# Second layer norm of a one-core transformer layer: root, norms, stores and loads of the tail reordered

## The chip, the cores and the metric

One core of a Trainium2 chip runs the whole layer. The metric is device microseconds (us) of one execution. The core has five engines that run their own instruction streams and meet by semaphores: TensorE (PE), VectorE (DVE), ScalarE (ACT), GpSimd (POOL) and SyncE (SP), which here only issues DMA transfers.

## The reference

The input is 16 sequences of 512 tokens with 256 features. A linear attention block (16 heads) and a mixture of experts (8 experts, two chosen per token, 128 slots per expert in each of 8 groups of 1024 tokens) each end in a residual and a layer norm. What the change touches is the last line only:

```
x = layernorm(x + attention(x))
x = layernorm(x + ffn(x))

layernorm(x): m = mean(x); v = var(x); (x - m) / sqrt(v + eps)
ffn(x): h = gelu(expert_in @ wi); expert_out = h @ wo
        out = einsum("gech,gtec->gth", expert_out, combine)
```

## The kernel before

The attention runs first, over 64 tiles of 128 tokens. Its normed result x1 goes to a DRAM tensor `sums`, and each token's row is scattered to the slots of its two experts. Then come 16 expert blocks: eight experts times two halves of the groups (groups 0 to 3, groups 4 to 7; the order is such that the last four blocks are, by half, first, first, second, second). A block has 512 rows. Its first phase is the hidden layer in eight pieces f = 0..7: PE forms a piece (six products, L757 to L759, because each fp32 operand is split in a high and a low part), ACT takes the gelu (`gelu`, L690), DVE splits the result (`split_hidden`, L1209 and L1211). PSUM and the buffer `hid` both have two turns, so piece f of PE waits for the gelu of f - 2, and the gelu of f waits for the split of f - 2. The second phase is the output in four groups j = 0..3: PE, then ACT weights it by the router's probability (`weighted`, L698), then POOL adds the rows into `sums` by an indirect DMA with addition (`add_rows`, L557), one per group.

The second norm works on eight groups of 1024 tokens, 1 MB each, in tiles `x2_rows[0..7]` of 128 partitions by 8 tokens by 256 features (group 5 lies in `x1g`, groups 6 and 7 in the raw weight buffers). For each group, SP loads it (`load_sums`, L423, after all of its additions have landed), DVE takes the statistics (`statistics`, L1265, 8 instructions), a mean and a variance (`variance`, L89 to L97, 7 small instructions) and the inverse root by Newton steps (`inverse_root`, L104 to L112, 10 small instructions, each waiting for the one ahead), and a shift for ACT (L1276). The norm itself is one instruction per token column, 8 per group: on ACT (L705) for the groups in `ACT_NORMS` = (2, 3, 4, 5, 6), on DVE (L1270) for groups 0, 1 and 7. SP stores the group (`store`, L427) once all 8 are counted on `x2_done[g]`.

The first half's additions end after block 13, so groups 0 to 3 are loaded during block 14, and DVE takes their statistics and variance behind its own work for that block. In block 15 (the last) DVE does `expert_block` first and then the root (`second_norm`); ACT's share of the first half (groups 2 and 3) stands after each `weighted` of the last block, 4 tiles each. After that DVE treats groups 4 and 5 together, then 6 and 7: statistics, variance, root, norms.

SP has one queue and executes its list in order: loads 0 to 3, load 4, store 0, load 5, store 1, loads 6 and 7, stores 2 to 7. Each waits for its own semaphore, and everything behind it waits too.

Of the kernel before, what the change touches and what calls it, by code (L numbers as in the profile page):

```python
# [26 lines left out]
G = SEQS // SPG  # L27
TPG = SPG * TPS
# [9 lines left out]
BLK_G = 4  # L38
BLKS = G // BLK_G
HALF_G = G // 2  # L40
ACT_NORMS = (2, 3, 4, 5, 6)
EMPTY_DMAS = SLOTS // (BLK_G * CAP) + 1
PIECES = 4
BLOCKS = E * BLKS
# [35 lines left out]
def norm_tiles(m, name, n):  # L80
    return NormTiles(m.sb(name + "_stats", [P, n, 6]),
                     [m.sb(f"{name}_{x}", [P, n]) for x in ("mean", "ve", "rstd", "diff", "tmp")])


def variance(dve, ln, norm):

    even, odd = norm.stats[:, :, 1:3], norm.stats[:, :, 4:6]
    ln.wait()
    ln.step(dve.tensor_tensor(norm.mean[:, :], even[:, :, 0], odd[:, :, 0], ALU.add))  # L89
    ln.step(dve.tensor_tensor(norm.diff[:, :], even[:, :, 0], odd[:, :, 0], ALU.subtract))  # L90
    ln.step(dve.tensor_tensor(norm.tmp[:, :], even[:, :, 1], odd[:, :, 1], ALU.add))
    ln.wait()
    ln.step(dve.tensor_scalar(norm.mean[:, :], norm.mean[:, :], 0.5, None, ALU.mult))
    ln.step(dve.scalar_tensor_tensor(norm.diff[:, :], norm.diff[:, :], 0.25, norm.diff[:, :], ALU.mult, ALU.mult))
    ln.step(dve.tensor_scalar(norm.tmp[:, :], norm.tmp[:, :], 1.0 / D, EPS, ALU.mult, ALU.add))
    ln.wait()
    ln.step(dve.tensor_tensor(norm.ve[:, :], norm.tmp[:, :], norm.diff[:, :], ALU.add))  # L97
# [43 lines left out]
def layer(nc, ctx, X, Wq, Wk, Wv, Wo, w_router, w1, w2, out):  # L141
# [39 lines left out]
    norm2 = norm_tiles(m, "n2", HALF_G * TPG)  # L181
# [91 lines left out]
    x2_done = [m.sem(f"x2_done{g}") for g in range(G)]  # L273
# [23 lines left out]
    def norm2_cols(g, n=1):  # L297

        return slice(g % HALF_G * TPG, (g % HALF_G + n) * TPG)

    def last_pair(n):

        return isinstance(n, int) and n >= BLOCKS - 4
# [22 lines left out]
    def _(sp):  # L326
# [94 lines left out]
        def load_sums(g):  # L421
            sp.wait_ge(added[g], 16 * E)
            sp.dma_start(x2_rows[g], group_rows[g]).then_inc(x2_ld[g], 16)  # L423

        def store(g):
            sp.wait_ge(x2_done[g], TPG)
            sp.dma_start(out_rows[g], x2_rows[g]).then_inc(out_st, 16)  # L427
# [1 line left out]
        for g in range(HALF_G):  # L429
            load_sums(g)  # L430

        load_sums(4)
        store(0)
        load_sums(5)
        store(1)
        load_sums(6)
        load_sums(7)
        for g in range(2, G):
            store(g)
        sp.wait_ge(out_st, 16 * G)  # L440
        for p in range(SPG):
# [133 lines left out]
    def _(act):  # L575
# [100 lines left out]
        def split_hi(ld, raw, hi, e, i, done):  # L676


            act.wait_ge(ld, 16 * (e + 1))
            act.activation(piece(hi, i), piece(raw, i), ACT.Copy).then_inc(done, 1)  # L680

        def rows_hi(n):
            for k in range(KD):
                act.wait_ge(in_ps, KD * n + k + 1)
                act.activation(inT_hi[:, k, :], bR[k], ACT.Copy).then_inc(in_hi, 1)

        def gelu(n, f):
            act.wait_ge(hid_ps, FT * n + f + 1)
            act.wait_ge(hid_done, FT * n + f + 1)
            act.activation(hid[f % 2][:, :], bH[f % 2], ACT.Gelu_apprx_tanh).then_inc(gelu_done, 1)  # L690

        def weighted(n, k, j):

            if j == 0:

                act.wait_ge(to_done, 2 * (n + 1))
            act.wait_ge(out_ps, BLK_G * n + j + 1)
            act.activation(y[k % 2][:, j, :], bO[j % 2][:, 0:D], ACT.Copy,  # L698
                           scale=weight[k % 2][:, j:j + 1]).then_inc(y_done, 1)

        def norm_rows(g, tiles):
            act.wait_ge(shift2_done, max(1, g // 2))
            for t in tiles:
                col = norm2_cols(g).start + t
                act.activation(x2_rows[g][:, t, :], x2_rows[g][:, t, :], ACT.Identity,  # L705
                               bias=norm2_shift[:, col:col + 1], scale=norm2.rstd[:, col:col + 1]).then_inc(x2_done[g], 1)

        def expert_block(n, k, e, last=False):

            for f in range(FT):  # L710
                gelu(n, f)
            if not last:
                rows_hi(n + 1)
            for j in range(BLK_G):
                weighted(n, k, j)
                if last:

                    for g in ACT_NORMS:
                        if g < HALF_G:
                            norm_rows(g, range(2 * j, 2 * j + 2))  # L720
                if k == 0:
                    split_hi(w2_ld, w2_raw, w2_hi[1], e + 1, j, w2_hi_done)
                if k == 2 and not last_pair(n):
                    split_hi(w1_ld, w1_raw, w1_hi[0], e + 2, j, w1_hi_done)
                if k == 3 and not last_pair(n):
                    split_hi(w2_ld, w2_raw, w2_hi[0], e + 2, j, w2_hi_done)
                    split_hi(w1_ld, w1_raw, w1_hi[1], e + 3, j, w1_hi_done)
# [17 lines left out]
        for k in range(1, 4):  # L745
            expert_block(BLOCKS - 4 + k, k, E - 2, last=(k == 3))


        for g in range(HALF_G, G):
            if g in ACT_NORMS:  # L750
                norm_rows(g, range(TPG))


    @block.tensor
# [242 lines left out]
    def _(dve):  # L997
# [195 lines left out]
        def slot_tokens(n, k, e, loads):  # L1193

            dve.wait_ge(rows_ld[k % 2], 16 * loads)
            if not (isinstance(n, int) and n < 2):
                dve.wait_ge(added_seen, BLK_G * (n - 1))
            dve.tensor_copy(to[k % 2][:, :], rows[k % 2][:, :, TOKEN]).then_inc(to_done, 1)
            dve.tensor_copy(weight[k % 2][:, :], rows[k % 2][:, :, PROBS + e] if isinstance(e, int) else
                            rows[k % 2][:, :, bass.ds(e + PROBS, 1)].rearrange("p j o -> p (j o)")).then_inc(to_done, 1)  # L1200

        def rows_lo(n):
            for k in range(KD):
                dve.wait_ge(in_hi, KD * n + k + 1)
                dve.tensor_tensor(inT_lo[:, k, :], bR[k], f32(inT_hi[:, k, :]), ALU.subtract).then_inc(in_lo, 1)

        def split_hidden(n, f):
            dve.wait_ge(gelu_done, FT * n + f + 3)
            dve.tensor_copy(hid_hi[:, f, :], hid[f % 2][:, :]).then_inc(hid_hi_done, 1)  # L1209
            dve.wait_ge(hid_hi_done, FT * n + f + 1)  # L1210
            dve.tensor_tensor(hid_lo[:, f, :], hid[f % 2][:, :], f32(hid_hi[:, f, :]), ALU.subtract).then_inc(hid_done, 1)  # L1211
# [13 lines left out]
        def expert_block(n, k, e, next_e, loads):  # L1225

            for f in range(FT):
                split_hidden(n, f)
            if next_e is not None:
                rows_lo(n + 1)  # L1230
                slot_tokens(n + 1, k + 1, next_e, loads)
            if not last_pair(n):
                split_weights(k, e)
# [28 lines left out]
        def statistics(g, ln2):  # L1262
            dve.wait_ge(x2_ld[g], 16)
            for t in range(TPG):
                ln2.step(dve.bn_stats(norm2.stats[:, norm2_cols(g).start + t, :], x2_rows[g][:, t, :]))  # L1265

        def norm_rows(g):
            for t in range(TPG):
                col = norm2_cols(g).start + t
                dve.tensor_scalar(x2_rows[g][:, t, :], x2_rows[g][:, t, :], norm2.mean[:, col:col + 1],  # L1270
                                  norm2.rstd[:, col:col + 1], ALU.subtract, ALU.mult).then_inc(x2_done[g], 1)

        def second_norm(part, cols, groups):

            inverse_root(dve, ln2, part)
            dve.scalar_tensor_tensor(norm2_shift[:, cols], part.mean[:, :], -1.0, part.rstd[:, :],  # L1276
                                     ALU.mult, ALU.mult).then_inc(shift2_done, 1)
            for g in groups:
                if g not in ACT_NORMS:
                    norm_rows(g)  # L1280

        expert_block(BLOCKS - 3, 1, E - 2, E - 2, E)
        expert_block(BLOCKS - 2, 2, E - 2, E - 1, E)
# [1 line left out]
        for g in range(HALF_G):  # L1285
            statistics(g, ln2)
        variance(dve, ln2, norm2)
        expert_block(BLOCKS - 1, 3, E - 2, None, None)
        second_norm(norm2, slice(0, HALF_G * TPG), range(HALF_G))
        for g in range(HALF_G, G, 2):  # L1290

            for h in ACT_NORMS:
                if h % HALF_G in (g % HALF_G, g % HALF_G + 1) and h < HALF_G:
                    dve.wait_ge(x2_done[h], TPG)
            part = norm2.part(norm2_cols(g, 2))
            statistics(g, ln2)
            statistics(g + 1, ln2)
            variance(dve, ln2, part)
            second_norm(part, norm2_cols(g, 2), (g, g + 1))

# [21 lines left out]
```

## Time and profile before

| what | us |
|---|---|
| median of 3 runs | 936.46 |
| the runs | 931.0, 936.46, 936.72 |
| the profiled execution, its own time | 931.63 |
| its span in the trace | 929.7 |

The span runs from the first to the last instruction; 1.9 us of the profiled execution's time lie around it. The trace has one row per instruction or merged run of instructions: start, duration, engine, line, operation, output <- input. SPq is SP's queue: a DMA row there is the issue, not the transfer.

### The profile page before, as it was taken

Reading aid. Unit: us, or ns where it says so; the run is one execution under the profiler, and the core shown is the slowest. Engines: PE = TensorE matmul, PEld = TensorE weight load, DVE = VectorE, ACT = ScalarE, POOL = GpSimd, SP = SyncE. Lnnn points to the kernel's source line nnn. Section 1 sums busy time; section 2 is a strip of 40 time slices with the busy share of each in tenths; the row PEclk is TensorE's granted clock in tenths of the full one; section 3 lists DMA queues with packets and bytes.
Section 4 is the critical chain, followed back from the end, with each engine's and each line's share of the span. In section 5 each row is a group of like instructions: output and inputs, shape, how many; then the busy total and the mean of one; then the engine's idle time right before and its main releaser. Section 6 shows DMA issues by size and latency. Waiting matters only on the chain. (4 is left out here: it accounts for less than half of the span.)

```text
span 929.7 us, 23368 instructions
## 1 busy us (share of the span) xinstructions
PE 847.0 (91%) x9232; PEld 733.0 (79%) x9232; DVE 585.5 (63%) x1398; ACT 377.5 (41%) x987; POOL 316.1 (34%) x335
## 2 busy tenths in 40 slices
PE   6999999999999999999968939999999999999930
PEld 5888888888888888888845839998999899999930
DVE  2566777768777687776757714565456545654955
ACT  3343434434344343443413413444344434543345
POOL 3331072350723507234173363333233323332220
PEclk9999999999999999999997979999999999999975
DMA  9912022220222202222032153453235423327189
GB/s 307 332 49 69 26 91 74 89 98 28 87 74 91 96 29 87 74 90 75 25 121 89 50 152 80 93 145 88 43 92 137 92 47 92 92 47 204 24 234 331
DMA packets 86335, 96.26 MB, mean 104 GB/s; under 512 B 7038, under 2 KB 82084, under 8 KB 86256
## 3 DMA queue, kind: packets, MB, share of 16 engines
q1 hardware_dynamic: 70896, 77.74, 25.5%
q0 software_dynamic: 15360, 17.35, 10.1%
q8 instruction: 64, 1.05, 0.5%
q14 instruction: 15, 0.12, 0.0%
HBM read 51.91 MB, written 52.04 MB: 112 GB/s over the span
## 5 line engine op out<-in xcount | busy, mean ns | idle before, releaser
L557 POOL DMA_INDIRECT sums<-y,to x64 | 111.3, 1739 | 237.5 <-ACT y L698 213.4
L1030 DVE TENSOR_TENSOR s_sb<-bS,cmask 128x1024 f32<-128x1024 f32 x128 | 150.6, 1217 | 27.4 <-PE bS L818 27.2
L493 POOL DMA_INDIRECT slots<-x1g,idx_g x128 | 126.1, 985 | 69.6 <-issue 36.2
L690 ACT ACTIVATE hid<-bS 128x512 f32<-128x512 f32 x128 | 76.1, 598 | 99.3 <-PE bS L759 90.0
L757 PE MATMUL bS<-inT_hi,w_lo 128*128 128x512 f32 x256 | 102.9, 402 | 6.6 <-ACT hid L690 6.6
L584 ACT ACTIVATE q_exp<-bQ,parity 128x256 f32<-128x256 f32 x128 | 53.7, 471 | 133.7 <-PE bQ L759 133.7
L758 PE MATMUL bS<-inT_lo,w_hi 128*128 128x512 f32 x256 | 101.7, 397 | 0.0
L759 PE MATMUL bS<-inT_hi,w_hi 128*128 128x512 f32 x256 | 101.6, 397 | 0.0
L1209 DVE CAST hid_hi<-hid 128x512 fp32r<-128x512 f32 x128 | 56.4, 441 | 69.9 <-ACT hid L690 68.7
L1211 DVE TENSOR_TENSOR hid_lo<-hid,hid_hi 128x512 fp32r<-128x512 f32 x128 | 89.0, 695 | 4.4
L857 PE MATMUL bV<-wo,yT 128*128 128x264 f32 x256 | 74.9, 416 | 7.4 <-DVE r L1039 1.1
L1191 DVE TENSOR_TENSOR w_lo<-w_raw,w_hi 128x512 fp32r<-128x512 f32 x52 | 34.6, 690 | 69.6 <-ACT w_hi L680 69.6
L818 PE MATMUL bS<-q_exp,kT 32*128 32x256 f32 x1024 | 73.4, 400 | 1.4 <-ACT kT L600 0.7
L757 PE MATMUL bQ<-xT_hi,wq_lo 128*128 128x128 f32 x256 | 74.2, 290 | 0.0
L757 PE MATMUL bY<-w_hi,hid_lo 128*128 128x256 f32 x256 | 73.8, 288 | 0.0
L758 PE MATMUL bY<-w_lo,hid_hi 128*128 128x256 f32 x256 | 72.4, 283 | 0.0
L759 PE MATMUL bY<-w_hi,hid_hi 128*128 128x256 f32 x256 | 72.4, 283 | 0.0
L757 PE MATMUL bQ<-w_hi,hid_lo 128*128 128x256 f32 x256 | 72.4, 283 | 0.0
L759 PE MATMUL bQ<-w_hi,hid_hi 128*128 128x256 f32 x256 | 72.3, 282 | 0.0
L758 PE MATMUL bQ<-w_lo,hid_hi 128*128 128x256 f32 x256 | 72.3, 282 | 0.0
L758 PE MATMUL bQ<-xT_lo,wq_hi 128*128 128x128 f32 x256 | 70.9, 277 | 0.0
L759 PE MATMUL bQ<-xT_hi,wq_hi 128*128 128x128 f32 x256 | 70.9, 277 | 0.0
(158 smaller groups left out, 2035.4 us busy)
## 6 DMA issues: line engine op xcount, KB each, us to landing
slots<-rows SPq DMA_DIRECT2D x16, 544.0 KB, 9.4
rows<-slots SPq DMA_DIRECT2D x16, 544.0 KB, 5.7
x_sb<-in_L_attn_X SPq DMA_DIRECT2D x16, 512.0 KB, 4.4
w_raw<-in_L_ffn_wi SPq DMA_DIRECT2D x8, 1024.0 KB, 7.6
w_raw<-in_L_ffn_wo SPq DMA_DIRECT2D x8, 1024.0 KB, 5.9
sums<-x1g SPq DMA_DIRECT2D x16, 512.0 KB, 2.9
xin<-in_L_attn_X SPq DMA_DIRECT2D x15, 512.0 KB, 4.6
x<-sums SPq DMA_DIRECT2D x5, 1024.0 KB, 7.0
```

Source lines behind the costliest of these rows:

```text
L493: pool.indirect_dma_start(slots, bass.IndirectOffsetOnAxis(ap=idx_g[:, j:j + 1], axis=0), x1g[:, half * TPS + t, :], None, bounds_check=la ...
L557: pool.indirect_dma_start(sums, bass.IndirectOffsetOnAxis(ap=to[k % 2][:, j:j + 1], axis=0), y[k % 2][:, j, :], None, compute_op=ALU.add). ...
L584: act.activation(q_exp[:, :, j, :], bQ[:, 0:D].rearrange("p (h q) -> p h q", h=KD), ACT.Copy, scale=parity[:, j:j + 1])
L690: act.activation(hid[f % 2][:, :], bH[f % 2], ACT.Gelu_apprx_tanh).then_inc(gelu_done, 1)
L757: pe.matmul(o, w_lo, y_hi, start=first, stop=False)
L758: pe.matmul(o, w_hi, y_lo, start=False, stop=False)
L759: return pe.matmul(o, w_hi, y_hi, start=False, stop=last)
L818: ins = pe.matmul(bS[i // 2][:, i % 2, h * D:(h + 1) * D], kT[strip, h, :], q_exp[strip, h, :, :], start=True, stop=True)
L857: ins = pe.matmul(bV[:, 0:D + E], yT[:, h, :], wo[:, h, :], start=(h == 0), stop=(h == KD - 1))
L1030: dve.tensor_tensor(s_sb[r % 2][:, 2 * half:2 * half + 2, :, :, :].rearrange("p i h j q -> p (i h j) q"), bS[half][:, :, :].rearrange("p i ...
L1209: dve.tensor_copy(hid_hi[:, f, :], hid[f % 2][:, :]).then_inc(hid_hi_done, 1)
L1211: dve.tensor_tensor(hid_lo[:, f, :], hid[f % 2][:, :], f32(hid_hi[:, f, :]), ALU.subtract).then_inc(hid_done, 1)
```

## The change

- The root of the first half (`second_root`) is taken by DVE before `expert_block` of the last block, right behind the variance.
- Group 0 is normed by ACT, one tile behind each of the eight gelus of the last block. Groups 1 and 2 are normed by ACT, two tiles of each behind each `weighted` (before: groups 2 and 3). Group 3 is normed by DVE behind its last `split_hidden` (before: groups 0 and 1).
- Groups 4 to 7 are split between the two engines: tiles 0 to 3 of each on ACT, 4 to 7 on DVE (before: groups 4, 5, 6 on ACT, 7 on DVE). DVE norms its tiles of groups 4 and 5 ahead of the statistics of 6 and 7.
- SP issues stores 0, 1, 3, 2 and then loads 4, 5, 6, 7 and stores 4 to 7.

```diff
-ACT_NORMS = (2, 3, 4, 5, 6)
+ACT_TILES = TPG // 2
@@ sync
-        load_sums(4)
-        store(0)
-        load_sums(5)
-        store(1)
-        load_sums(6)
-        load_sums(7)
-        for g in range(2, G):
+        for g in (0, 1, 3, 2):
+            store(g)
+        for g in range(HALF_G, G):
+            load_sums(g)
+        for g in range(HALF_G, G):
             store(g)
@@ scalar, expert_block
             for f in range(FT):
                 gelu(n, f)
+                if last:
+                    norm_rows(0, (f,))
...
             for j in range(BLK_G):
                 weighted(n, k, j)
                 if last:
-                    for g in ACT_NORMS:
-                        if g < HALF_G:
-                            norm_rows(g, range(2 * j, 2 * j + 2))
+                    for g in (1, 2):
+                        norm_rows(g, range(2 * j, 2 * j + 2))
...
         for g in range(HALF_G, G):
-            if g in ACT_NORMS:
-                norm_rows(g, range(TPG))
+            norm_rows(g, range(ACT_TILES))
@@ vector
-        def norm_rows(g):
-            for t in range(TPG):
+        def norm_rows(g, tiles):
+            for t in tiles:
...
-        def second_norm(part, cols, groups):
+        def second_root(part, cols):
             inverse_root(dve, ln2, part)
             dve.scalar_tensor_tensor(norm2_shift[:, cols], part.mean[:, :], -1.0, part.rstd[:, :],
                                      ALU.mult, ALU.mult).then_inc(shift2_done, 1)
-            for g in groups:
-                if g not in ACT_NORMS:
-                    norm_rows(g)
...
         variance(dve, ln2, norm2)
+        second_root(norm2, slice(0, HALF_G * TPG))
         expert_block(BLOCKS - 1, 3, E - 2, None, None)
-        second_norm(norm2, slice(0, HALF_G * TPG), range(HALF_G))
+        norm_rows(HALF_G - 1, range(TPG))
         for g in range(HALF_G, G, 2):
-            for h in ACT_NORMS:
-                if h % HALF_G in (g % HALF_G, g % HALF_G + 1) and h < HALF_G:
-                    dve.wait_ge(x2_done[h], TPG)
+            for h in (g - HALF_G, g - HALF_G + 1):
+                dve.wait_ge(x2_done[h], TPG)
             part = norm2.part(norm2_cols(g, 2))
             statistics(g, ln2)
             statistics(g + 1, ln2)
             variance(dve, ln2, part)
-            second_norm(part, norm2_cols(g, 2), (g, g + 1))
+            second_root(part, norm2_cols(g, 2))
+            norm_rows(g, range(ACT_TILES, TPG))
+            norm_rows(g + 1, range(ACT_TILES, TPG))
```

## Rows read from the trace of the kernel before

**Rows 1.** The page: busy time of each engine over the whole span

```profile
PE 847.0 (91%) x9232; PEld 733.0 (79%) x9232; DVE 585.5 (63%) x1398; ACT 377.5 (41%) x987; POOL 316.1 (34%) x335
```

**Rows 2.** Chain that ended last, from 880 us: start, duration, what

```profile
892.44 10.56 DMA x1g<-sums
903.02 2.72 DVE n_stats L1265 x8
...
908.96 5.41 DVE n_stats L1265 x16
...
918.77 2.95 ACT w_raw L705 x6
```

**Rows 3.** Timeline of SP's queue, 860 to 930 us: issues of loads and stores

```profile
888.77 0.37 SPq L423 DMA_DIRECT2D x<-sums  x1
889.19 0.59 SPq L427 DMA_DIRECT2D out<-x  x1
892.44 0.37 SPq L423 DMA_DIRECT2D x1g<-sums  x1
892.85 4.10 SPq L427 DMA_DIRECT2D out<-x  x1
...
921.75 1.00 SPq L427 DMA_DIRECT2D out<-w_raw  x2
```

**Rows 4.** Waits of SP, 880 to 930 us: total, times, longest

```profile
SPq L137 <- DMA out<-w_raw: 6.3, 1, 6.3
```

**Rows 5.** Timeline of ACT, last block and tail

```profile
870.41 0.60 ACT L690 ACTIVATE hid<-bS 128x512 f32<-128x512 f32 x1 [0.91 <-PE bS L759]
871.77 0.60 ACT L690 ACTIVATE hid<-bS 128x512 f32<-128x512 f32 x1 [0.76 <-PE bS L759]
...
884.11 2.08 ACT L705 ACTIVATE x<-x,norm_shift,n_rstd 128x256 f32<-128x256 f32 x4 [0.76 <-DVE norm_shift L1276]
...
891.82 2.06 ACT L705 ACTIVATE x<-x,norm_shift,n_rstd 128x256 f32<-128x256 f32 x4
...
917.68 4.04 ACT L705 ACTIVATE w_raw<-w_raw,norm_shift,n_rstd 128x256 f32<-128x256 f32 x8 [0.65 <-DVE norm_shift L1276]
```

**Rows 6.** Timeline of DVE, last block and tail

```profile
871.51 0.42 DVE L1209 CAST hid_hi<-hid 128x512 fp32r<-128x512 f32 x1
...
881.63 0.17 DVE L104 TENSOR_SCALAR n_rstd<-n_ve 128x32 int32<-128x32 int32 x1
...
883.88 0.19 DVE L1276 SCALAR_TENSOR_TENSOR norm_shift<-n_mean,n_rstd 128x32 f32<-128x32 f32 x1
883.99 5.33 DVE L1270 TENSOR_SCALAR x<-x,n_mean,n_rstd 128x256 f32<-128x256 f32 x16
...
917.56 2.67 DVE L1270 TENSOR_SCALAR w_raw<-w_raw,n_mean,n_rstd 128x256 f32<-128x256 f32 x8
```

**Rows 7.** Timeline of PE: two stalls on a gelu, and the last block

```profile
501.64 0.62 PE L757 MATMUL bS<-inT_hi,w_lo 128*128 128x512 f32 x1 [2.77 <-ACT hid L690]
...
527.38 0.50 PE L757 MATMUL bS<-inT_hi,w_lo 128*128 128x512 f32 x1 [1.80 <-ACT hid L690]
...
872.93 0.39 PE L757 MATMUL bS<-inT_hi,w_lo 128*128 128x512 f32 x1
```

**Rows 8.** Windows: length, busy (count) by engine, PE's granted clock, DMA share, GB/s

```profile
889.50:903.00 13.50, 1.91 (x16) 1.70 (x15) 2.71 (x8) 3.94 (x9) 3.09 (x2) 0.68 1.05 294
...
912.00:918.00 6.00, 0.00 (x0) 0.00 (x0) 5.52 (x28) 5.35 (x12) 0.00 (x0) 0.50 1.09 386
918.00:921.70 3.70, 0.00 (x0) 0.00 (x0) 2.23 (x7) 3.70 (x8) 0.00 (x0) 0.50 0.96 340
...
501.60:508.70 7.10, 6.15 (x14) 4.35 (x15) 5.74 (x17) 1.62 (x3) 0.00 (x0) 0.52 0.00 0
...
527.40:531.00 3.60, 3.60 (x16) 2.99 (x17) 3.39 (x6) 1.58 (x3) 2.85 (x3) 1.00 0.17 57
```

**Rows 9.** DMA queues, 855 to 930 us: packets, MB, share of 16 engines

```profile
q0 software_dynamic: 1152, 1.05, 11.7%
```

## The prediction

> **What bounds the kernel now.** The page's first line says that PE is busy for 91% of the span [rows 1]; that is true of the attention and the experts, and the change leaves both alone but for the last block. So the next view is the chain that ended last, read from 880 us on. The reader is to see that from 892.4 us no PE row is in it: it goes through the load of group 5 (10.56 us, landing at 903.0), the statistics of group 5, the statistics of groups 6 and 7, and ACT's norms of group 6, which end at 918.77 + 2.95 = 921.72 [rows 2]. The timeline of SP's queue says why group 5 lands so late: its load was issued at 892.44, behind load 4 (888.77) and store 0 (889.19) [rows 3]. Behind ACT's last norm, stores 6 and 7 are issued together at 921.75, SP waits 6.3 us for them, and the span ends at 929.7 [rows 3, 4].
>
> So the end is: load 5 landed (T5 = 903.0), 18.7 us of DVE and ACT, 8.0 us of last stores and closing. From T5 to the last root DVE has no gap: statistics of 5, a root, statistics of 6 and 7, a root. Whatever moves T5, or is put on DVE behind it, moves the end by as much, as long as loads 6 and 7 are in time.
>
> **The root ahead of the last block.** The root and shift run from 881.63 to 884.07, so 2.44 us [rows 6]. Placed behind the variance they take DVE from about 871.6 to 874.1; the first split of the last block, begun at 871.51 before, waits until then. ACT has a worse wait: its list now holds norm (0, 0) right behind gelu 0 (870.41 to 871.01), that norm waits for the shift, and gelu 1 is queued behind it. Four norms take 2.08 us, so each some 0.5 us [rows 5]: the norm starts at 874.1, gelu 1 at 874.6 instead of 871.77, ending at 875.2. PE's piece 3 began at 872.93 [rows 7] and needs gelu 1: it begins at 875.25, 2.3 us late. After that a gelu (0.6) and a norm (0.5) fit in PE's period of 1.36 (870.41 to 871.77), so PE stays 2.3 us late, and with it the outputs and POOL's additions. What hid the root before was the output phase, in which DVE had no other work; at its new place nothing hides it. In return group 0 is normed by 883.3 and store 0 can go then instead of at 889.2, into an idle queue.
>
> Bounds of this step: at least 1.8 (the root also starts early enough that only DVE's split is late), at most 2.8 (the longest stall of this kind in the trace); I take 2.3.
>
> **The norms in the last block and the store order.** ACT has the same eight norms behind `weighted`, so they still end with the last block: the last four ran from 891.82 to 893.88 [rows 5], group 1's two are done after half of them, at 892.9, and 2.3 later that is 895.2. DVE's 8 norms of group 3 (2.67 us) are done near 887, but store 3 stands behind store 1 in SP's list. So stores 1, 3 and 2 are issued from 895.2 to 896.5, and load 4, which was issued at 888.77 before, stands behind them all, then load 5. Its additions have long landed; only the order holds it.
>
> How long until load 5 lands? Before, the first data of load 4 moved at 889.5, 0.7 us after its issue. From there to 903.0 the queue moved 294 GB/s x 13.5 us = 3.97 MB [rows 8]: load 4, store 0 and load 5 are 3.15 MB, two or three additions some 0.3 to 0.4, and about 0.45 MB is store 1, which stood behind. Now five transfers, 5.24 MB, have to pass from 895.9. A clean stretch with stores alone moved 386 GB/s [rows 8]: 13.6 us. One addition (group 7's) still falls in; eight took 11.7% of 75 us [rows 9], so 1.1 us each. The same 0.45 MB of overtaking costs 1.2 us. Sum 15.9: T5 = 911.8 instead of 903.0, +8.8. With no overtaking and no addition it is 909.5 (+6.5); with the slow start of the window before (its average of 294 GB/s for all) some 913.4 (+10.4).
>
> The Trainium skill, "DMA: Bandwidth & Descriptors" (Specifications), gives an HBM limit per core of about 358 GB/s; the row here shows 386 on one core. By the page the five transfers would take an estimated 14.6 us, and the sum would be 1.0 higher; the row decides. The same page ("Queues, rings and completion order") says that a queue's descriptors are consumed in ring order on each engine, while the completions of the engines need not be in that order. That speaks against putting loads that the end waits for behind stores that nothing waits for; the trace agrees, with 0.45 MB of the transfer behind moved before load 5 was complete.
>
> **The split of groups 4 to 7.** DVE's share of groups 4 and 5 (8 instructions, 2.67 us by the last row [rows 6]) now stands between the first root and the statistics of 6 and 7: +2.7 on the chain. Before, DVE did nothing there. Loads 6 and 7 are due 2.7 and 5.4 us after load 5; DVE wants them 8.6 and 11.3 after it, so they are no bound. ACT's 8 norms of groups 4 and 5 take 4.0 and run beside DVE. At the end ACT still has 8 norms (4 of group 6, 4 of group 7) in 4.04 us [rows 5], so the last store is ready no sooner after the root. But group 6 is ready after 2.1 instead of 4.04, so the last 2 MB begin 1.9 us sooner. Before, the pair took 6.3 us from its issue [rows 4], which is the queue's time for 2 MB, so this gives back 1.9 (bounds: 0, if store 7 alone needs the pair's 6.3 from its own issue; 2.0). DVE's new waits on groups 0 to 3 are met by 896.2, when ACT ends its list of the last block, long before DVE comes to them.
>
> **Sum.** T5 +8.8, DVE's norms +2.7, last stores -1.9: +9.6 us. On the profiled execution (931.63) that is 941.2; the median shown is 4.8 higher than that execution, and on it the sum gives 946.0, +1.0%. The bounds of the terms put this case at +6.7 (a stall of 1.8, load 5 at 909.5 less that 0.5, 2.0 back) to +13.6 (2.8, 913.4 and 0.5 more, nothing back).
>
> **Rivals.**
>
> *PE's clock falls in the new stall (slower still).* Where PE waited 2.77 us for a gelu, at 501.64, its granted clock was 0.52 over the next 7.1 us, the lower of its two levels, 1.2 GHz; where it waited 1.80 us, at 527.38, it stayed at 1.00 over the next 3.6 [rows 7, 8]. The new stall is about 2.15 by the same reading, nearer to the second. If it falls, 14 matmuls go at some 0.425 us instead of 0.23: with the same 7 us, 2.8 us lost, passed on through the outputs to store 1: +12.4, 948.9. Chance 0.2.
>
> *The queue's bytes set the end, not DVE (not slower).* From 903 to 918 the queue has no idle time, at 386 GB/s [rows 8]. If the end is the queue's total, store 0 goes early for nothing and 11 transfers are left from 895.9: 11.5 MB at 386 GB/s is 29.9, with one addition 31.0, so the last lands at 926.9 against 928.05 before: -1.1, 935.3. This decides if the DVE and ACT work behind load 5 (now 21.4 us) is covered by transfers that still have to go. For it speaks the saturated stretch; against it that the queue ran down to 340 GB/s before the last pair, which waited for ACT [rows 3, 8], and that load 5 has six transfers behind it, 16 us. Chance 0.12.
>
> *Faster.* It needs load 5 earlier than before, so stores 1 to 3 out of the queue by 888.8; ACT's list keeps group 1 until 892.9 even without the stall [rows 5]. For a surprise 0.03.
>
> ScalarE could also need another function table for the norm between gelus; the rows of ACT show the norm (L705) right after the block's gelus and copies with no load of a table between, so I give it no case of its own.
>
> **How the numbers follow.** Forecast case 0.65, clock 0.2, bytes 0.12, surprise 0.03. A measurement of this kernel tells about 1% from no change, 9.4 us; the forecast's +9.6 lies on that line, so its 0.65 is divided into 0.34 above and 0.31 below. The clock case is above (0.2), the bytes case below it (0.1, with 0.02 for faster). Slower by over 1%: 0.54; within: 0.41; faster: 0.05. Likeliest time 946.0. The range: from 938 (931.6 + 6.5, since half of the executions shown lie near 931) to 951 (936.5 + 13.6 and a little); the bytes case is left out.
>
> **What would show it.** In the profile of the changed kernel: the root near 871.6 to 874.1 and gelu 1 near 874.6; a stall of PE of about 2.15 us ahead of piece 3, with the clock at 1.00 behind it (or 0.5, the first rival); store 0 issued near 883 and stores 1, 3, 2 near 895 to 896.5; load 5 landing near 912 and DVE idle until then; 2.7 us of norms between the first root and the statistics of group 6; store 6 some 2 us ahead of store 7. It is wrong if load 5 lands near 903, if store 1 goes before 890, or if the span ends more than 10 us after the last norm.

## The result, and the profile after

| | before | changed |
|---|---|---|
| median of 7 runs, us | 932.32 | 943.89 |
| lowest to highest | 931.0 to 936.72 | 941.4 to 946.84 |
| profiled execution: own time, span | 931.63, 929.7 | 946.53, 944.6 |

The ratio is 1.0113, 95% interval [1.0083, 1.0142]: slower by some 10.5 us, where +9.6 was forecast. The two profiled spans differ by more, 14.9. Part of that is no cost of the change: the last block's first gelu begins at 872.66 instead of 870.41, and all code ahead of it is the same. Over all the profiled executions of this study that start lay between 868.84 and 874.51. So spans are compared from this gelu on. From it to the end of the span it was 59.3 us before (929.7 - 870.41) and is 71.9 now: +12.6.

Lines of kernel.py shift by a few in each version: in the changed kernel the gelu is L688, ACT's norm L703, PE's pieces L754 to L756, DVE's statistics L1262, its norm L1267 and the shift L1273.

The chain that ended last, changed kernel, from 897 us on (start, duration, what), answers to [rows 2]:

```profile
898.19 0.99 ACT x L703 x2
899.20 0.38 SPq L427
899.62 0.58 SPq L427
900.25 1.41 SPq L427
901.70 3.44 SPq L423
905.19 12.23 DMA x1g<-sums
917.44 2.72 DVE n_stats L1262 x8
...
923.36 1.38 DVE x L1267 x4
924.74 1.29 DVE x1g L1267 x4
926.03 5.25 DVE n_stats L1262 x16
...
935.68 2.95 ACT w_raw L703 x6
```

Before, the chain entered the load of group 5 from an addition that had just landed. Now it enters from ACT's last two norms of group 1, through the issues of three stores and of load 4, to the same load. That is the order of SP's list made visible. Behind the load stand DVE's norms of groups 4 and 5, which were not on the chain before.

SP's queue, changed kernel, answers to [rows 3]; the first row merges store 0, issued at 887.32, with stores 1, 3 and 2:

```profile
887.32 14.34 SPq L427 DMA_DIRECT2D out<-x  x4
901.70 3.44 SPq L423 DMA_DIRECT2D x<-sums  x1
905.19 3.19 SPq L423 DMA_DIRECT2D x1g<-sums  x1
```

PE, DVE and ACT at the start of the last block, changed kernel, three timelines that answer to [rows 5 to 7]:

```profile
877.50 0.53 PE L754 MATMUL bS<-inT_hi,w_lo 128*128 128x512 f32 x1 [2.15 <-ACT hid L688]
```

```profile
873.88 0.18 DVE L104 TENSOR_SCALAR n_rstd<-n_ve 128x32 int32<-128x32 int32 x1
...
876.14 0.19 DVE L1273 SCALAR_TENSOR_TENSOR norm_shift<-n_mean,n_rstd 128x32 f32<-128x32 f32 x1
```

```profile
872.66 0.60 ACT L688 ACTIVATE hid<-bS 128x512 f32<-128x512 f32 x1 [0.91 <-PE bS L756]
876.36 0.60 ACT L703 ACTIVATE x<-x,norm_shift,n_rstd 128x256 f32<-128x256 f32 x1 [3.10 <-DVE norm_shift L1273]
876.87 0.58 ACT L688 ACTIVATE hid<-bS 128x512 f32<-128x512 f32 x1
```

ACT sits idle for 3.10 us between gelu 0 and gelu 1, waiting for the shift with the first norm of group 0, and PE waits 2.15 us for that gelu. What follows is in the windows of the changed kernel (PE's granted clock is the third number from the end, then DMA share and GB/s), which answer to [rows 8]:

```profile
878.00:881.00 3.00, 3.00 (x9) 2.33 (x8) 1.84 (x4) 1.72 (x4) 0.00 (x0) 0.50 0.00 0
881.00:885.00 4.00, 4.00 (x19) 3.28 (x18) 2.91 (x6) 2.60 (x6) 0.00 (x0) 0.97 0.00 0
...
899.90:907.00 7.10, 0.00 (x0) 0.00 (x0) 0.00 (x0) 0.25 (x1) 0.63 (x1) 0.63 1.02 306
907.00:909.00 2.00, 0.00 (x0) 0.00 (x0) 0.00 (x0) 0.00 (x0) 0.00 (x0) 0.50 1.09 382
909.00:911.00 2.00, 0.00 (x0) 0.00 (x0) 0.00 (x0) 0.00 (x0) 0.00 (x0) 0.50 0.95 196
911.00:917.40 6.40, 0.00 (x0) 0.00 (x0) 2.71 (x8) 0.00 (x0) 0.00 (x0) 0.50 1.09 368
899.90:917.40 17.50, 0.00 (x0) 0.00 (x0) 2.71 (x8) 0.25 (x1) 0.63 (x1) 0.55 1.04 325
```

In this execution the clock fell to 0.50, 1.2 GHz, from 878 to 881. And the queue moved 325 GB/s from the first data of store 1 to the landing of load 5, not 386. It was slow in two places: 306 GB/s up to 907.0, when group 7's addition landed, 8.0 us behind its start on POOL (898.99), and 196 GB/s from 909 to 911.

### The profile page after: what moved, and what is told of

Read it like the earlier page. It is cut to its first block and busy times, and to the rows that moved or that the text cites. A ratio compares the mean times of both kernels' runs of the same rounds, so it can differ in the third digit from the quotient of the medians.

```text
span 944.6 us, 23369 instructions
## 1 busy us (share of the span) xinstructions
PE 851.4 (90%) x9232; PEld 736.8 (78%) x9232; DVE 585.8 (62%) x1398; ACT 377.4 (40%) x987; POOL 315.5 (33%) x335
## 5 line engine op out<-in xcount | busy, mean ns | idle before, releaser
L688 ACT ACTIVATE hid<-bS 128x512 f32<-128x512 f32 x128 | 76.1, 598 | 96.9 <-PE bS L756 87.7
L754 PE MATMUL bS<-inT_hi,w_lo 128*128 128x512 f32 x256 | 103.6, 405 | 8.7 <-ACT hid L688 8.7
L756 PE MATMUL bS<-inT_hi,w_hi 128*128 128x512 f32 x256 | 102.4, 400 | 0.0
L1188 DVE TENSOR_TENSOR w_lo<-w_raw,w_hi 128x512 fp32r<-128x512 f32 x52 | 34.7, 690 | 69.6 <-ACT w_hi L678 69.6
L754 PE MATMUL bY<-w_hi,hid_lo 128*128 128x256 f32 x256 | 74.5, 291 | 0.0
L754 PE MATMUL bQ<-xT_hi,wq_lo 128*128 128x128 f32 x256 | 74.3, 290 | 0.0
L756 PE MATMUL bY<-w_hi,hid_hi 128*128 128x256 f32 x256 | 73.2, 286 | 0.0
L754 PE MATMUL bQ<-w_hi,hid_lo 128*128 128x256 f32 x256 | 72.5, 283 | 0.0
L756 PE MATMUL bQ<-w_hi,hid_hi 128*128 128x256 f32 x256 | 72.4, 283 | 0.0
L756 PE MATMUL bQ<-xT_hi,wq_hi 128*128 128x128 f32 x256 | 70.9, 277 | 0.0
```

What stands on the lines that cost most here:

```text
L754: pe.matmul(o, w_lo, y_hi, start=first, stop=False)
L756: return pe.matmul(o, w_hi, y_hi, start=False, stop=last)
```

## The experiments

Every experiment is split at the same marks: the first gelu of the last block (G), the start of group 5's statistics (T5, load 5 landed), the last norm, the end of the span. The spans between the marks, in us, from the start and end times in the timelines of each profiled execution; "hidden" is from the first gelu of the last block to the start of the eighth:

| kernel | hidden | G to T5 | T5 to last norm | last norm to end | G to end | ratio [95%] |
|---|---|---|---|---|---|---|
| before | 9.5 | 32.6 | 18.7 | 8.0 | 59.3 | |
| changed | 13.6 | 44.8 | 21.2 | 6.0 | 71.9 | 1.0113 [1.0083, 1.0142] |
| e1_loads_first | 12.0 | 31.8 | 21.2 | 6.8 | 59.8 | 1.001 [0.9985, 1.0034] |
| e2_act_4_5 | 12.0 | 43.2 | 18.6 | 6.3 | 68.1 | 1.0132 [1.0113, 1.0152] |
| e3_late_norms | 11.3 | 42.5 | 21.2 | 6.0 | 69.7 | 1.0143 [1.0121, 1.0164] |
| e4_before_stores_first | 9.5 | 39.6 | 18.6 | 8.0 | 66.2 | 1.0102 [1.0069, 1.0135] |
| e5_halved_last_groups | 9.5 | 32.3 | 18.9 | 6.4 | 57.6 | 0.997 [0.9949, 0.9991] |
| e6_spread_root | 9.8 | 34.7 | 18.6 | 6.4 | 59.7 | 1.0024 [1.0002, 1.0046] |
| e7_three_tiles_on_act | 9.8 | 34.6 | 17.8 | 7.2 | 59.6 | 1.001 [0.9986, 1.0035] |
| e8_loads_4_5_first | 9.5 | 28.2 | 19.6 | 9.2 | 56.9 | 0.9988 [0.9964, 1.0013] |
| e9_one_store_early | 9.8 | 30.3 | 19.6 | 6.4 | 56.3 | 0.9969 [0.9949, 0.999] |
| e10_changed_again | 13.6 | 44.8 | 21.2 | 6.0 | 72.0 | 1.0122 [1.0084, 1.0161] |

**e1_loads_first.** One edit to the changed kernel:

```diff
-        for g in (0, 1, 3, 2):
-            store(g)
+        store(0)
         for g in range(HALF_G, G):
             load_sums(g)
-        for g in range(HALF_G, G):
+        for g in (1, 3, 2, 4, 5, 6, 7):
             store(g)
```

> The changed kernel with one edit: SP issues store 0, then loads 4 to 7, then stores 1, 3, 2 and the rest. Theory (the store order delays load 5): load 5 lands some 11 us after the issue of load 4, as before the change less store 0, so near 906 where the profile of the changed kernel has 917.4; everything behind it follows, about -11 us against the changed kernel, ratio to the kernel before near 1.000. Rival (the stall of PE and DVE's added norms are the cost, the queue's order is hidden): at most -3 us, ratio 1.008 or more. Rival (the queue's bytes set the end): the last store lands where it did, within 2 us of the changed kernel.

SP's queue in e1:

```profile
887.59 0.38 SPq L427 DMA_DIRECT2D out<-x  x1
895.24 0.37 SPq L423 DMA_DIRECT2D x<-sums  x1
897.35 0.37 SPq L423 DMA_DIRECT2D x1g<-sums  x1
```

Load 5 landed at 906.3, 31.8 us behind G, and the time went back to that of the kernel before: 1.001. The early root, its 2.15 us stall and DVE's added norms are all still in this kernel. So the order of the stores and loads is what makes the change slow. The +0.5 in G to end does not mean that the rest is free: stall, norms and last stores come to 2.4 + 2.5 - 1.2 = +3.7. But e1's list is also better than that of the kernel before, in which store 0 stood between loads 4 and 5; here it goes earlier, into an idle queue, and load 5 lands 0.8 us sooner behind G than before, in spite of the stall. These 3.2 us pay for most of the rest. The rival by which the stall and the norms are the cost is out, and so is the one by which the queue's bytes set the end of the changed kernel.

**e2_act_4_5.** The changed kernel with the norms of groups 4 and 5 on ACT alone:

```diff
-            norm_rows(g, range(ACT_TILES))
+            norm_rows(g, range(TPG if g < G - 2 else ACT_TILES))
...
-            norm_rows(g, range(ACT_TILES, TPG))
-            norm_rows(g + 1, range(ACT_TILES, TPG))
+            if g == G - 2:
+                norm_rows(g, range(ACT_TILES, TPG))
+                norm_rows(g + 1, range(ACT_TILES, TPG))
```

> The changed kernel with one edit: groups 4 and 5 are normed by ACT alone, as before the change; 6 and 7 stay halved. Theory (DVE's 8 norms stand on the chain): the statistics of group 6 begin right behind the first root of the tail, -2.7 us from load 5's landing to the last root; ratio near 1.0085. Rival (something else, a load or ACT's longer list, takes their place): the gap from load 5's landing to ACT's last norm stays near 21.2 us.

From T5 to the last norm it is 18.6 instead of 21.2, -2.6: DVE's eight norms were on the chain at full price. The end took 0.3 of it back. The measured ratio, 1.0132, does not show the gain; its interval overlaps that of the changed kernel, which was timed in another session, so only the trace decides here.

**e3_late_norms.** Group 0's norms begin behind gelu 2:

```diff
-                if last:
-                    norm_rows(0, (f,))
+                if last and f > 1:
+                    norm_rows(0, (f - 2,) if f < FT - 1 else range(f - 2, FT))
```

> The changed kernel with one edit: group 0's norms on ACT begin behind gelu 2 instead of gelu 0 (the last three behind gelu 7), so that ACT never waits for the root with a gelu queued behind. The root stays early. Theory (ACT's wait makes most of the stall, DVE's late splits the rest): PE's stall goes from 2.15 to about 1.3 us and moves from piece 3 to piece 4, and the granted clock stays at 1.00 behind it: -0.8 us, or -2.6 against an execution in which the clock fell. Rival (the root on DVE alone makes the stall): it stays at 2 us or more. Rival (the fall of the clock has nothing to do with the length of this stall): the clock falls here too.

PE and ACT in e3, two timelines:

```profile
874.31 0.50 PE L754 MATMUL bS<-inT_hi,w_lo 128*128 128x512 f32 x1 [1.43 <-ACT hid L688]
```

```profile
873.66 0.60 ACT L688 ACTIVATE hid<-bS 128x512 f32<-128x512 f32 x1 [2.86 <-DVE hid_lo L1208]
```

The stall is 1.43, expected 1.3, and gelu 2 now waits for DVE's first split, not for a norm. The hidden phase is 11.3 long, 0.7 less than in e2, and the granted clock was 1.00 from 873 to 880. Both parts of the stall are as supposed: ACT's queued norm 0.7, the root ahead of the splits the rest. The time (1.0143) does not resolve 0.7 us.

**e4_before_stores_first.** The kernel before with the new order and nothing else:

```diff
-        load_sums(4)
-        store(0)
-        load_sums(5)
-        store(1)
-        load_sums(6)
-        load_sums(7)
-        for g in range(2, G):
-            store(g)
+        for g in range(HALF_G):
+            store(g)
+        for g in range(HALF_G, G):
+            load_sums(g)
+        for g in range(HALF_G, G):
+            store(g)
```

> The kernel before with one edit: SP issues stores 0 to 3 and then loads 4 to 7. No early root, no new split of the norms. Theory: store 3 can go at 893.9, load 4 right behind it, with only stores 2 and 3 still in the queue; load 5 lands near 908.5 instead of 903.0, +5.5 us, ratio 1.006. Rival (the order alone costs nothing): ratio 1.000, load 5 near 903. Rival (the whole cost of the change is the order): +9 us or more.

T5 came 7.0 us later (39.6 against 32.6) and the end 6.9. Direction and mechanism are as expected, the size is 1.5 too small, by nearly the same amount as in the prediction. The ratio, 1.0102, is more than 6.9 us of trace would give, but its interval takes that in. Here, too, the queue slows down about where it turns from stores to loads: 215 GB/s from 902 to 904. The window of 899.90 to 917.40 above has the explanation for the changed kernel: 325 GB/s over 17.5 us is 5.69 MB, 0.13 less than the five transfers, the addition and the overtaking that the prediction counted (5.24, 0.13 and 0.45), so the bytes were not too few; the rate was too high.

**e5_halved_last_groups.** The kernel before with groups 6 and 7 halved, SP's order and groups 0 to 5 as they were:

```diff
@@ scalar
-            if g in ACT_NORMS:
-                norm_rows(g, range(TPG))
+            norm_rows(g, range(TPG if g < G - 2 else TPG // 2))
@@ vector
-                if g not in ACT_NORMS:
+                if g < 2:
                     norm_rows(g)
+                elif g >= G - 2:
+                    norm_rows(g, range(TPG // 2, TPG))
```

> The kernel before with one edit: groups 6 and 7 are each halved between ACT (tiles 0 to 3) and DVE (4 to 7); groups 0 to 5 and SP's order stay. Theory (the last two stores begin 2 us sooner and take the queue's time for 2 MB): from ACT's last norm to the end of the span 6.0 to 6.3 us instead of 8.0, -1.9 us in all, ratio 0.998. Rival (the last store sets the end by itself, from ACT's last norm): 8.0 stays, ratio 1.000.

From the last norm to the end it is 6.4 instead of 8.0, and the ratio is 0.997 [0.9949, 0.9991]. This is the one part of the change that pays by itself.

**e6_spread_root, e7_three_tiles_on_act.** The root's eleven instructions stand two by two behind DVE's splits, so that none waits long; SP issues three stores and then the loads. e7 has three tiles of groups 6 and 7 on ACT instead of four. The core of the edit to the changed kernel:

```diff
+                for step in between[2 * f:2 * f + 2]:
+                    step()
...
-                if last:
-                    norm_rows(0, (f,))
+                if last and f > 5:
+                    norm_rows(0, (0,) if f < FT - 1 else range(1, 5))
...
-        for g in (0, 1, 3, 2):
+        for g in (3, 0, 1):
             store(g)
         for g in range(HALF_G, G):
             load_sums(g)
-        for g in range(HALF_G, G):
+        for g in (2, 4, 5, 6, 7):
             store(g)
```

> A version meant to keep what the change gives and drop what it costs: the first half's root goes in pairs of steps between DVE's splits of the last block, ACT norms group 0 from gelu 6 on and group 2 behind the weighted outputs, DVE norms groups 3 and 1 behind its last split, SP issues stores 3, 0, 1, then loads 4 to 7, then store 2 and the rest; groups 4 and 5 on ACT alone, 6 and 7 halved. Theory (each cost stands by itself): no stall of PE over 0.6 us in the last block, stores 3, 0 and 1 issued within 17 us of its first gelu, load 5 landed some 31 us after that gelu (before: 32.6), ACT's last norm 18.6 us behind, the end 6.3 behind that: some 56 us from the first gelu to the end instead of 59.3, -3 us, ratio 0.9965. Rival (three stores just ahead of the loads still hold load 5, or slow the additions that loads 6 and 7 wait for): load 5 at 34 us or later, ratio 1.001 or more.

> As e6_spread_root, with three tiles of groups 6 and 7 on ACT and five on DVE (six norms of 0.5 us beside ten of 0.33). Theory: the last norm 0.7 us sooner behind the last root, the end some 0.5 us sooner; in the time no more than -0.1%, so the trace has to show it. Rival (the queue's bytes set the end): the end does not move.

The early root and its norms cost 0.3 us there instead of 2.4 (hidden 9.8). Part of that is the norms, which begin behind gelu 6 here, so that no early gelu stands behind a norm that waits; in e3, which moves them alone, 1.8 was left (11.3 - 9.5). But load 5 landed 34.7 behind G: the rival of e6 held. SP's queue in e6:

```profile
887.64 3.73 SPq L427 DMA_DIRECT2D out<-x  x3
894.93 0.38 SPq L423 DMA_DIRECT2D x<-sums  x1
898.11 0.53 SPq L423 DMA_DIRECT2D x1g<-sums  x1
```

Load 4 is issued 7.1 us behind POOL's start of group 4's addition (887.82), where it was 4.0 before (884.81 to 888.77): the stores slow the very additions that the loads wait for. In e7 the last norm came 0.9 sooner behind T5 and the end did not move: 7.2 instead of 6.4. It is no backlog that holds it: from 916 to 920 the queue moved 52 GB/s. From 924 to 932 it moved 345 GB/s, the stores of groups 5, 6 and 7 one behind the other.

**e8_loads_4_5_first.** e5 with another list for SP:

```diff
         load_sums(4)
-        store(0)
         load_sums(5)
-        store(1)
+        store(0)
         load_sums(6)
         load_sums(7)
-        for g in range(2, G):
+        for g in range(1, G):
             store(g)
```

> The kernel before with groups 6 and 7 halved (as e5) and SP's list as load 4, load 5, store 0, load 6, load 7, store 1 and the rest: nothing of the first half's stores ahead of load 5. Theory (what stands ahead of load 5 is paid for in full): load 5 lands about 29.5 us after the first gelu of the last block instead of 32.6, and the end follows by 3 us and by the 1.9 of the halved groups, -4.5 us, ratio 0.995. Rival (with the chain that much shorter the queue's bytes set the end): -2 us or less, the last two stores with a backlog ahead of them.

T5 came 4.4 us sooner than before, more than expected, but only 2.4 arrived at the end, of which the halved groups alone gave 1.7 in e5: from the last norm to the end it is 9.2 instead of 6.4. In e8 the queue is busy while ACT does its last norms and to the end:

```profile
914.00:918.90 4.90, 0.00 (x0) 0.00 (x0) 3.30 (x13) 4.01 (x8) 0.00 (x0) 0.50 1.09 386
919.00:927.00 8.00, 0.00 (x0) 0.00 (x0) 0.00 (x0) 0.00 (x0) 0.00 (x0) 0.50 1.06 375
```

So the rival's mechanism holds in this kernel, though the end came 2.4 sooner where it said 2 or less: with the chain shorter, the bytes set the end. The ratio, 0.9988, does not tell this kernel from the one before.

**e9_one_store_early.** e6 with another list for SP:

```diff
-        for g in (3, 0, 1):
-            store(g)
-        for g in range(HALF_G, G):
-            load_sums(g)
-        for g in (2, 4, 5, 6, 7):
+        store(3)
+        load_sums(4)
+        load_sums(5)
+        store(0)
+        load_sums(6)
+        load_sums(7)
+        for g in (1, 2, 4, 5, 6, 7):
             store(g)
```

> As e6_spread_root, with SP's list as store 3, load 4, load 5, store 0, load 6, load 7, store 1 and the rest: one store in the time in which the queue has nothing else, and none just ahead of load 5. Theory: load 5 lands 28 to 29 us after the first gelu of the last block as in e8_loads_4_5_first, and the 1 MB that has gone early takes some 2.7 us off the backlog at the end: 54 to 55 us from that gelu to the end (before: 59.3, e8: 56.9), ratio 0.995. Rival (the early store slows the additions of groups 4 and 5 as in e6): load 5 later than 31 us, ratio 0.998 or more.

Load 5 landed at 30.3, between the two expectations: the one early store still held load 4 until 890.95, 6.4 behind its addition's start (884.58). Its end is the earliest of all, 56.3 behind G, but not the 54 to 55 of the theory, and the ratio is 0.9969 [0.9949, 0.999]. It is faster than the kernel before and than the changed one, though by its ratio no better than e5, which needs none of the new root.

**e10_changed_again.** The changed kernel once more.

> The changed kernel as it is, beside e9 on one chip and once more in a profile. Theory: ratio 1.011 to 1.014; some 70.2 us from the first gelu of the last block to the end if the clock stays at 1.00 behind the 2.15 us stall, 71.9 if it falls. Both are open, since two of the three executions with that stall kept it. Rival (the time behind the last block's first gelu differs by more than that between executions): another length altogether.

The same lengths within 0.1 us, and 1.0122. Windows of e10 and, with the same 2.15 us stall, of e2:

```profile
878.10:881.00 2.90, 2.90 (x9) 2.24 (x8) 1.89 (x4) 1.76 (x4) 0.00 (x0) 0.51 0.00 0
```

```profile
874.00:877.00 3.00, 2.95 (x13) 2.46 (x14) 2.75 (x6) 2.55 (x5) 0.00 (x0) 1.00 0.00 0
```

The clock fell behind the stall in both profiled executions of the changed kernel, and in neither e1 nor e2. What a fall costs is the difference of their hidden phases, 13.6 - 12.0 = 1.6 us. Why the same stall is followed by it in some executions stays open.

## Why the prediction came out as it did

*The early root.* Forecast: piece 3 of PE 2.3 late, a stall of 2.15. Measured: a stall of 2.15, and the hidden phase 12.0 instead of 9.5 where the clock stayed up (11.97 - 9.52), +2.4. e3 shows the two parts.

*The clock.* It stood as a rival, chance 0.2 and 2.8 us. In the two profiled executions of the changed kernel it happened, in two of its variants with the same stall it did not, and it cost 1.6, as it lasted some 3 us and not 7. The likeliest case was said to be a clock of 1.00; for the profiled execution that was the wrong branch, and two falls in four such executions make the chance look too low. It lies beside the main cost, not in place of it.

*The loads behind the stores.* The mechanism was right and carries the result: e1 issues the loads ahead of stores 1 to 3 and the loss is gone, e4 gives the kernel before the stores first and loses 6.9 us by the trace. Its size was off. Stall and clock apart, T5 came 44.8 - 32.6 - 4.0 = 8.1 later; the prediction had 8.8 - 2.3 = 6.5. The failed step is "a clean stretch with stores alone moved 386 GB/s: 13.6 us", applied to a stretch that was no such one: the first issue of store 1 to T5 took 18.2 us where 0.7 + 15.9 was summed. The bytes agree, including the overtaking, within 0.13 MB; the rate was 325 GB/s on average. At 386 the 5.69 MB would have taken 14.7 us, 2.8 less than the 17.5 measured. By the windows above, 1.5 of these fall into the first 7.1 us (306 GB/s, beside group 7's addition), 1.0 into the two us from 909 to 911 (196 GB/s, about where load 4 takes over from the stores, at a DMA share of 0.95), 0.3 into the loads behind (368). The 1.1 us that the prediction gave the addition cover about half of the first. Why the queue slows down in these two places stays open.

The slower window before, 294 GB/s, was kept only as the upper bound. By its rate five transfers take 17.8 us, so this bound should have read +10.7 and not +10.4; with the clock up T5 came 8.1 + 2.4 = 10.5 later, at the very end of it.

*DVE's norms of groups 4 and 5.* Forecast +2.7, measured +2.5 (21.2 against 18.7), and -2.6 where e2 takes them away.

*The last stores.* Forecast -1.9, measured -2.0 (6.0 against 8.0), and -1.6 alone in e5.

The sum with the clock up is 2.4 + 8.1 + 2.5 - 2.0 = 11.0 us against 9.6 forecast; with the fall 12.6, which is the profiled execution. The measured ratio, +10.5 us with 7.7 to 13.2, does not tell these apart.

*The time.* That the likeliest time, 946.0, lies 2.1 us from the median of 943.89 is in part luck. It stood on a median of three runs, 936.46, where that of seven is 932.32. The base was 4.1 too high and the sum 2.0 too low for the two medians (943.89 - 932.32 = 11.6), and the two errors offset each other.

*The rate of the queue.* The Trainium skill's figure of 358 GB/s ("DMA: Bandwidth & Descriptors", Specifications) was weighed against 386 in a clean stretch. The sum by the page, 1.0 more, would have been nearer, but not for its reason: the changed kernel's queue moved 382 GB/s from 907 to 909, above 358, and what lowers the mean to 325 is the slow start beside an addition and the dip of 2 us.

*The bytes as the bound.* In the changed kernel it was not so: e1 has the same transfers and ends 12 us sooner, 1.6 of it by the clock. In e8, whose chain is shorter, it is.

## What to carry to other kernels

In a queue that runs in order, put transfers that the critical chain reads ahead of those that nothing reads, also when the latter become ready first; here three stores ahead of one load cost 8 us, and putting the loads ahead of them gave it all back. When ACT or DVE has a list of its own work in a loop that PE depends on, an instruction that waits must not stand ahead of the loop's next step: spreading the same root over six gaps, with the waiting norms moved back, cost 0.3 us where a block of it with the norms in front cost 2.4. And look at what is second: once the chain is 4 us shorter (e8), the queue's bytes take the end. In e9 one store moved into time in which the queue was idle brought the end 0.6 us nearer, though load 5 landed 2.1 later; that is one trace of each, and the ratios of the two overlap.

## What was not expected of the hardware

Additions into DRAM by POOL's indirect DMA were landed, and the load behind them issued, 4.0 us behind their start beside an idle queue (884.81 to 888.77, group 4 before). With one store in flight it was 6.4 (e9), with three 7.1 (e6), and 8.0 for group 7 of the changed kernel: beside stores the additions land later, not only the loads. And the queue moved 196 GB/s at a DMA share of 0.95 in the 2 us about which loads took over from stores, where 382 was moved just before at 1.09; in e4 it was 215 in such a place.
